# Routing the q and k stacks through DRAM, and the layer norm's pass on VectorE, in an attention and mixture-of-experts kernel

## The chip, the cores and the metric

The kernel runs on one core of one Trainium2 chip. The metric is the device time of one execution in microseconds; of several runs the median counts. An execution's time stands beside its span, which goes from the first to the last instruction that the profile shows.

## What is computed

A layer over x of 8 batches x 1024 tokens x 512 channels in float32: a layer norm, attention with 16 heads of 32 channels over it, a mixture of 32 experts with one expert per token and a capacity of 320, and the sum of all.

```python
xn = _layernorm(x, axis=-1)
# attention on xn
q = (x @ Wq.T + bq).reshape(b, H, s, D)      # k, v alike; H = 16, D = 32
mask = (j >= i - W_SIZE) & (j < i + W_SIZE)  # W_SIZE = 128
qk = jnp.einsum('bhid,bhjd->bhij', q, k)
scores = jnp.where(mask, qk, 0.0) * scale    # outside the band a score is 0, not left out
probs = jax.nn.softmax(scores, axis=-1)
out = jnp.einsum('bhij,bhjd->bhid', probs, v).transpose(0, 2, 1, 3).reshape(b, s, e)
# experts on xn: top-1 routing, then silu(g) * u and the down product per expert
x = x + _L0_attn_ref(xn, ...) + _L0_ffn_ref(xn, ...)
```

The reshape to (b, H, s, D) does not split the channels: a head is 64 consecutive tokens' rows of 512 channels, read as 1024 positions of 32. So a quarter of a batch (256 tokens) holds four whole heads.

## The kernel before

The attention goes over 32 quarters (8 batches of 4), each of 256 tokens and four heads, and each quarter is worked through in 8 steps T of 128 positions. While quarter q's scores are worked on, q+1 is projected and q+2 is normalised. Every engine has its own program, written out by hand in the order of its steps, and waits on semaphores; a `wait_ge` stops all that is queued behind it on that engine. After the attention come the experts, which the change leaves as they are.

Float32 products are made of a rounded part (hi) and its remainder (lo). For the scores, q and k are each stacked on 96 partitions, three rows of 32 channels: q as hi, lo, hi, and k as hi, hi, lo, so that one product of 96 rows sums hi x hi, lo x hi and hi x lo. Channels of the projection lie on 128 partitions (four blocks of 32 channels) by 256 tokens, so each block of 32 partitions has to move to its place in the stack: 16 blocks c of 32 channels, 256 tokens each. Those moves are what the change is about. The way of q and k in quarter q:

- TensorE: `project(q+1, which, f)` in steps T = 0 to 3, two of 128 channels in each: q in T = 0 and 1, k in T = 2 and 3.
- ScalarE: `stage_out` (L629) brings each with its bias into `stage`; it waits until the transfers that read the last content have landed (for k those of q, for q those of the k before).
- GpSimd: `stage_split` (L1189, L1191) makes hi and lo in `stage`.
- SP: `move(q+1, which, half)` in T = 0 to 3 (L1364) sends eight parts of 64 KB, each a block of 32 partitions with two blocks c, from `stage` to the stack, hi and lo; `double` (L1374) copies the hi row to the stack's second hi row, for q in T = 2 and for k in T = 5, once all parts have landed.
- GpSimd: `copy_q` (L1202) in T = 4 to 7 casts a quarter of `q_land` into `qn` each.
- TensorE: `scores` (L386) of the next quarter's first step are issued in T = 7 and wait for the k stack and the first cast of q.

Beside it GpSimd makes the Newton steps for the layer norm's 1/sqrt in T = 3 (L1152 to L1158), the layer norm's pass over a tile of 128x512 in T = 4 and 5 (`layer_norm`, L1168), the residual sum in T = 6 and 7 (L1173), normalises attention rows in T = 1 and 5 (L1222) and at the end of a step makes a late add (L1232): the attention's finished rows plus stored x + xn. Late adds come in one batch after its last quarter: one a step, from T = 7 of the batch's last quarter to T = 6 of the next batch's first. SP fetches for them: `late_load` (L1401) in each step waits, since there is one buffer (three for the last batch), for the late add of the same step, and `late_store` (L1409, L1410) waits for that add too and writes two copies of the rows. Within SP's step the order is double, fetch of v, late load, move, store of v, stores of the normalised tiles (`norm_out`), loads of x, late store.

VectorE masks scores and takes row maxima (L915), copies one of the turned weight tiles out of PSUM each step (L926), takes the layer norm's statistics in T = 2 (`norm_stats`, `norm_scale`), and does the routing (`choose` in T = 2 with the one-hot passes of L866, `place` in T = 4) and the far part's sums in T = 1 and 5. TensorE turns the normalised tiles in T = 7 (`turn_x`, L300) for the projection of the quarter after the next.

Ahead of the loop a prologue does the same for quarter 0 and the tiles of quarter 1 in a written order: on GpSimd Newton, two passes, two residual sums, eight splits, Newton, two passes, four casts of q, two residual sums.

## Time and profile before

| | us |
|---|---|
| median of 3 runs | 2415.31 |
| lowest and highest run | 2411.37, 2416.14 |
| the profiled execution's own time | 2414.24 |
| its span | 2412.5 |
| TensorE busy | 2281.1 (95%) |
| VectorE busy | 1608.2 (67%) |
| ScalarE busy | 1500.4 (62%) |
| GpSimd busy | 1576.8 (65%) |

In the span, the prologue ends at about 71 us, the attention's loop goes on to about 1600 and the experts fill the rest. The profile is of one execution. Rows name a line of the kernel, the engine (PE is TensorE with PEld its weight loads, DVE VectorE, ACT ScalarE, POOL GpSimd, SPq SP's queue), the operation, and the tiles out<-in. A bracket in a timeline is the engine's idle time just before, and who ended it. A granted clock of 1.00 is 2.4 GHz and 0.50 is 1.2 GHz. The DMA share is the mean busy share of the 16 DMA engines, and packets in flight side by side can take it above 1. A quarter is counted here from one start of `router_products` (step T = 0) to the next.

### The profile page before, as it was taken

The page shows a single profiled execution, that of the slowest core. Times are in us where ns is not written, and L with a number is a line of the kernel's source. Part 1 is how long each engine was busy: PE and PEld are TensorE (multiplying, and loading weights), DVE is VectorE, ACT ScalarE, POOL GpSimd, SP SyncE. Part 2 cuts the span into 40 slices and gives each one's busy share as a digit, 9 for nine tenths or more (in the row PEclk, how much of TensorE's full clock was granted, in tenths as well). Part 3 has the DMA queues.
Part 4 walks back from the last instruction along what each step waited for, and adds up shares of the span by engine and source line. Part 5 has one row for each costly group of instructions (what it writes and reads, how often), then busy time and mean ns, then how long its engine had stood idle before and what let it go on. Part 6 is the DMA issues. An engine that isn't in the chain of part 4 may idle for free.

```text
span 2412.5 us, 54870 instructions
## 1 busy us (share of the span) xinstructions
PE 2281.1 (95%) x19764; PEld 2014.2 (83%) x19764; DVE 1608.2 (67%) x4247; ACT 1500.4 (62%) x4302; POOL 1576.8 (65%) x1885
## 2 busy tenths in 40 slices
PE   5999999999999999999999999978999999999998
PEld 4888878888888888888887888857889898989897
DVE  3777767777777767777777787775555555555543
ACT  2677767777777767777776776773444444444442
POOL 6566765676666766676677666626767666666663
PEclk8999999999999999999999999988999999999999
DMA  5545665665575575576566557447656565656561
GB/s 158 121 122 119 188 153 125 162 169 131 140 207 120 126 210 123 123 189 154 123 161 174 131 139 198 109 127 252 221 193 216 177 226 180 210 180 212 184 209 54
DMA packets 359119, 393.05 MB, mean 163 GB/s; under 512 B 170686, under 2 KB 236350, under 8 KB 356800
## 3 DMA queue, kind: packets, MB, share of 16 engines
q1 hardware_dynamic: 336832, 339.30, 51.4%
q0 software_dynamic: 22016, 50.24, 6.2%
q8 instruction: 158, 2.59, 0.5%
q14 instruction: 113, 0.93, 0.1%
HBM read 196.50 MB, written 105.01 MB: 125 GB/s over the span
## 4 chain that ended last, share of the span: by engine, by line
PE 73%; ACT 7%; SPq 5%; DVE 5%; POOL 4%; issue 3%; DMA 3%; POOLq 0%; ACTq 0%; DVEq 0%
PE p_proj L314 14%; PE p_score L541 9%; PE p_turn L541 9%; PE p_turn L400 8%; PE p_proj L563 7%; PE p_proj L324 6%; PE p_score L386 5%; PE p_att L417 4%; ACT prob L660 4%; SPq L1364 4%; PE p_att L563 4%; PE p_misc L366 2%; DVE prob L915 2%; PE p_misc L514 2%; PE p_misc L437 1%
## 5 line engine op out<-in xcount | busy, mean ns | idle before, releaser
L915 DVE CUSTOM_DVE_ANT_0 prob<-p_score,mask 128x384 f32<-128x384 f32 x768 | 581.1, 831 | 193.4 <-PE p_score L386 186.1
L660 ACT ACTIVATE prob<-prob,neg_max 128x384 f32<-128x384 f32 (+1 forms) x1024 | 595.1, 582 | 16.6
L400 PE MATMUL p_turn<-ident,prob 128*128 128x128 f32 x2816 | 440.9, 280 | 34.5 <-ACT prob L660 34.5
L400 PEld LDWEIGHTS p_turn<-ident,prob 128*128 128x128 f32 x2816 | 335.2, 143 | 77.1 <-ACT prob L660 43.5
L314 PE MATMUL p_proj<-xt,wt 128*128 128x256 f32 x3072 | 387.7, 282 | 8.7 <-DVE xt L833 5.7
L314 PEld LDWEIGHTS p_proj<-xt,wt 128*128 128x128 f32 x3072 | 380.0, 190 | 14.7 <-issue 13.5
L674 ACT ACTIVATE probT<-p_turn 128x512 f32<-128x512 f32 x448 | 262.7, 587 | 150.4 <-PE p_turn L400 150.4
L386 PE MATMUL p_score<-ks,qn 96*128 96x384 f32 (+1 forms) x1024 | 310.4, 379 | 35.7 <-DMA ks<-ks 23.4
L1189 POOL CAST stage<-stage 128x256 fp32r<-128x256 f32 x256 | 101.6, 397 | 365.6 <-ACT stage L629 365.1
L1202 POOL CAST qn<-q_land 96x1024 fp32r<-96x1024 f32 x128 | 258.4, 2021 | 0.0
L541 PE MATMUL p_score<-xe,wsplit 128*128 128x320 f32 x1536 | 253.9, 315 | 3.7 <-DVE hid L1032 2.3
L737 ACT ACTIVATE wsplit<-wraw 128x2048 fp32r<-128x2048 f32 x96 | 180.0, 1908 | 119.2 <-PE p_att L563 118.4
L541 PE MATMUL p_turn<-xe,wsplit 128*128 128x320 f32 x1536 | 247.0, 310 | 0.0
L541 PEld LDWEIGHTS p_score<-xe,wsplit 128*128 128x128 f32 x1536 | 232.1, 190 | 8.7 <-DVE hid L1032 2.7
L1284 POOL TENSOR_TENSOR wsplit<-wraw,wsplit 128x2048 fp32r<-128x2048 f32 x32 | 156.2, 4882 | 126.1 <-ACT wsplit L737 126.1
L541 PEld LDWEIGHTS p_turn<-xe,wsplit 128*128 128x128 f32 x1536 | 231.6, 188 | 0.0
L755 ACT ACTIVATE hparts<-hid 128x320 fp32r<-128x320 f32 x128 | 60.4, 472 | 270.3 <-DVE hid L1032 270.3
L386 PEld LDWEIGHTS p_score<-ks,qn 96*128 96x128 f32 x1024 | 162.2, 195 | 59.0 <-DVE row_max L915 19.4
L417 PE MATMUL p_att<-probT,vn 128*32 128x128 f32 x5632 | 209.9, 280 | 0.0
L1015 DVE TENSOR_TENSOR wsplit<-wraw,wsplit 128x2048 fp32r<-128x2048 f32 x64 | 149.9, 2343 | 79.6 <-ACT wsplit L737 79.6
L1191 POOL TENSOR_TENSOR stage<-stage 128x256 fp32r<-128x256 f32 x256 | 187.8, 734 | 20.5
L324 PE MATMUL p_proj<-wt,xt 128*128 128x512 f32 x768 | 191.2, 398 | 3.2 <-issue 3.2
(136 smaller groups left out, 4075.2 us busy)
## 6 DMA issues: line engine op xcount, KB each, us to landing
q_land<-stage SPq DMA_DIRECT2D x512, 64.0 KB, 2.0
ks<-stage SPq DMA_DIRECT2D x512, 64.0 KB, 2.1
wraw<-in_L_ffn_w_gate SPq DMA_DIRECT2D x32, 1024.0 KB, 5.7
wraw<-in_L_ffn_w_up SPq DMA_DIRECT2D x32, 1024.0 KB, 6.7
wraw<-in_L_ffn_w_down SPq DMA_DIRECT2D x32, 1024.0 KB, 5.1
res<-in_L_attn_x SPq DMA_DIRECT2D x64, 256.0 KB, 3.1
sum_rows<-res SPq DMA_DIRECT2D x64, 256.0 KB, 3.1
xn_rows<-xn SPq DMA_DIRECT2D x64, 256.0 KB, 3.1
```

The lines of the kernel that those rows point to most:

```text
L314: m = e.matmul(p_proj[:, r, 0:QT], wt[:, which, a, k, f * P:(f + 1) * P], xt[:, b, k, :], start=i == 0, stop=i == 3 * KT - 1)
L324: m = e.matmul(p_proj[:, t, :], xt[:, a, k, t * P:(t + 1) * P], wt[:, 2, b, k, :], start=i == 0, stop=i == 3 * KT - 1)
L386: e.matmul(p_score[:, g % 2, 0:CH * nj * TT], qn[:, row + T * TT:row + (T + 1) * TT, :].rearrange("p t c -> p (t c)"), ks[q % 2][:, :, row ...
L400: m = e.transpose(p_turn[:, n % 2, g * P:(g + 1) * P], prob[:, (s * QH + g) % SR, jj * P:(jj + 1) * P], ident[:])
L417: m = e.matmul(p_att[g * D:(g + 1) * D, col:col + P], vn[:, q % 2, first + jj, g * D:(g + 1) * D], probT[:, turn_no[s, jj] % PR, g * P:(g ...
L541: m = e.matmul(bank[:, n % 2, 0:CAP], wsplit[:, i % RS, a, k, f * P:(f + 1) * P], xe[:, x_ % 2, b, k, :], start=j == 0, stop=j == 3 * KT - 1)
L563: m = e.matmul(ybank[n % 3][0:wd, :], hparts[:, a, f, r * P:r * P + wd], wsplit[:, i % RS, b, f, :], start=j == 0, stop=j == 3 * KT - 1)
L660: a = e.activation(prob[:, slot, 0:wd], prob[:, slot, 0:wd], ACT.Exp, bias=neg_max[:, par, T, g:g + 1], scale=SCALE, accum_out=row_sum[:, ...
L674: e.activation(probT[:, n % PR, :], p_turn[:, n % 2, :], ACT.Copy).then_inc(s_turned[0], 1)
L915: e.tensor_tensor_reduce(prob[:, slot, 0:CH * wd].rearrange("p (t c) -> p c t", c=CH), p_score[:, g % 2, 0:CH * wd].rearrange("p (c t) -> ...
L1191: e.tensor_tensor(lo.bitcast(F32R), lo, hi, ALU.subtract).then_inc(s_plo, 1)
L1202: e.tensor_copy(dst[:, :, cut, :], src[:, :, cut, :]).then_inc(s_copy, 1)
```

## The change

In DRAM there is a new tensor `qk_rows`, with hi and lo of every channel side by side, and `stage` is laid out so that hi and lo of one channel block are neighbours. SP puts each half (two channel blocks, hi and lo, 512 KB in rows of 2 KB) into `qk_rows` in one transfer in T = 0 to 3, and gets each stack with three transfers of 512 KB, one for each row of 32 partitions, in pieces of 1 KB: that of q in T = 2 and that of k in T = 4 (the copy of k was in T = 5). The gets wait until both puts have landed. `stage_out` waits for a put where it waited for eight parts. The layer norm's pass moves from GpSimd's steps 4 and 5 to VectorE's, between the step's second masked scores and the copy of the turned weights; in the prologue it follows `norm_scale` at both places.

```diff
+    qk_rows = nc.dram_tensor("qk_rows", [2, E, 2, QT], F32, kind="Internal").ap()
...
-        stage = sb1("stage", [P, 2, KT, QT])
+        stage = sb1("stage", [P, KT, 2, QT])
...
         def landing(q, which):
-            return (q_land, s_q, 0, 1, 2) if which == 0 else (ks[q % 2], s_k[q % 2], 0, 2, 1)
+            return (q_land, s_q, 48 * (q + 1)) if which == 0 else (ks[q % 2], s_k[q % 2], 48 * (q // 2 + 1))
...
                 if which:
-                    w.wait_ge(s_q[half], 128 * (q + 1))
+                    w.wait_ge(s_put[0][half], 16 * (q + 1))
                 elif q:
-                    w.wait_ge(s_k[(q - 1) % 2][half], 128 * ((q - 1) // 2 + 1))
+                    w.wait_ge(s_put[1][half], 16 * q)
...
+            def layer_norm(tt):
+                q, j = divmod(tt, TPQ)
+                w.wait_ge(s_newton, 12 * (q + 1))
+                if q:
+                    w.wait_ge(s_xturn, tt - TPQ + 1)
+                    w.wait_ge(s_xnst[j], 16 * q)
+                    w.wait_ge(s_resadd, tt - TPQ + 1)
+                e.tensor_scalar(xn[:, j, :], res[:, tt % XR, :], moments[:, j, 0:1], rstd[:, j:j + 1], ALU.subtract,
+                                ALU.mult).then_inc(s_xn, 1)
...
                         norm_scale(q + 2)
+                    if T in (4, 5):
+                        layer_norm((q + 2) * TPQ + T - 4)
                 if s < NS:
                     turned(s)
...
             norm_scale(0)
+            for tt in range(TPQ):
+                layer_norm(tt)
             weights_lo(0)
...
             norm_scale(1)
+            for tt in range(TPQ, 2 * TPQ):
+                layer_norm(tt)
             for t in range(TPQ):
                 v_add(0, t)
...
                     if T == 3:
                         newton_steps(q + 2)
-                    if T in (4, 5):
-                        layer_norm((q + 2) * TPQ + T - 4)
...
-            def move(q, which, half):
-                dst, landed, hi_row, lo_row, _ = landing(q, which)
+            def put(q, which, half):
                 w.wait_ge(s_plo, 2 * KT * q + KT * which + 2 * half + 2)
+                if q:
+                    _, landed, n = landing(q - 1, which)
+                    w.wait_ge(landed, n)
+                e.dma_start(qk_rows[which, 2 * half * P:(2 * half + 2) * P].rearrange("(f p) a t -> p f (a t)", p=P),
+                            stage[:, 2 * half:2 * half + 2].rearrange("p f a t -> p f (a t)")).then_inc(
+                                s_put[which][half], 16)
+
+            def get(q, which):
+                dst, landed, _ = landing(q, which)
+                for half in range(2):
+                    w.wait_ge(s_put[which][half], 16 * (q + 1))
                 if which == 0:
                     w.wait_ge(s_copy, 4 * q)
                 elif q >= 2:
                     w.wait_ge(s_score, (q - 1) * NT * QH)
-                for part, row in ((0, hi_row), (1, lo_row)):
-                    for c4 in range(4):
-                        e.dma_start(
-                            dst[row * D:(row + 1) * D, 8 * half + c4:8 * half + c4 + 5:4, :].bitcast(F32),
-                            stage[c4 * D:(c4 + 1) * D, part, 2 * half:2 * half + 2, :],
-                        ).then_inc(landed[half], 16)
-
-            def double(q, which):
...
+                for row, part in enumerate(((0, 1, 0), (0, 0, 1))[which]):
+                    e.dma_start(dst[row * D:(row + 1) * D, :, :].bitcast(F32),
+                                qk_rows[which, :, part, :].rearrange("(c d) t -> d c t", d=D)).then_inc(landed, 16)
...
                     if T == 2:
-                        double(q + 1, 0)
-                    if T == 5:
-                        double(q + 1, 1)
+                        get(q + 1, 0)
+                    if T == 4:
+                        get(q + 1, 1)
...
                     if T < 4:
-                        move(q + 1, T // 2, T % 2)
+                        put(q + 1, T // 2, T % 2)
...
-            for half in range(2):
-                move(0, 0, half)
-            double(0, 0)
-            for half in range(2):
-                move(0, 1, half)
-            double(0, 1)
+            for which in range(2):
+                for half in range(2):
+                    put(0, which, half)
+                get(0, which)
```

## Rows read from the trace of the kernel before

**Rows 1.** one ordinary quarter, then long ones: length, PE busy, clock, DMA share, GB/s

```profile
213.10:260.50 47.40, 46.23 (x474) 1.00 0.55 129
...
260.50:314.10 53.60, 47.56 (x474) 0.94 0.77 223
456.60:508.80 52.20, 47.22 (x475) 0.97 0.76 222
...
sum 372.30, PE 334.09; mean PE 47.73
```

**Rows 2.** TensorE's waits, 72 to 1535: total us, times, longest

```profile
PE p_score L386 <- DMA ks<-ks: 23.4, 5, 5.1
PE p_score L386 <- POOL qn L1202: 7.8, 2, 4.0
```

**Rows 3.** timeline, TensorE, end of a long quarter: start, us, what [idle before]

```profile
300.55 0.60 PE L300 MATMUL p_proj<-ident,xn 128*128 128x128 f32 x4
306.23 0.77 PE L386 MATMUL p_score<-ks,qn 96*128 96x256 f32 x2 [5.08 <-DMA ks<-ks]
```

**Rows 4.** timeline, SP's queue, the same long quarter

```profile
282.40 7.12 SPq L1364 DMA_DIRECT2D ks<-stage  x8
...
291.19 5.07 SPq L1364 DMA_DIRECT2D ks<-stage  x8
...
298.98 0.56 SPq L1374 DMA_DIRECT2D ks<-ks  x1
```

**Rows 5.** timeline, GpSimd, the same long quarter: late adds

```profile
272.61 1.30 POOL L1232 TENSOR_TENSOR ao<-ao,late 128x512 f32<-128x512 f32 x1
...
287.22 1.28 POOL L1232 TENSOR_TENSOR ao<-ao,late 128x512 f32<-128x512 f32 x1
```

**Rows 6.** timeline, SP's queue, an ordinary quarter

```profile
222.55 6.27 SPq L1364 DMA_DIRECT2D q_land<-stage  x8
...
244.90 0.56 SPq L1374 DMA_DIRECT2D ks<-ks  x1
```

**Rows 7.** timeline, GpSimd, the same ordinary quarter

```profile
235.28 0.74 POOL L1191 TENSOR_TENSOR stage<-stage 128x256 fp32r<-128x256 f32 x1
...
239.20 2.03 POOL L1202 CAST qn<-q_land 96x1024 fp32r<-96x1024 f32 x1
```

**Rows 8.** DMA issues: count, KB each, median us to landing

```profile
ks<-ks SPq DMA_DIRECT2D x32, 512.0 KB, 4.3
v_rows<-stage_v SPq DMA_DIRECT2D x32, 512.0 KB, 2.8
```

**Rows 9.** stretches of part transfers, of the k copy, after a stall

```profile
219.00:221.00 2.00, 2.00 (x17) 1.00 0.48 107
246.00:248.00 2.00, 2.00 (x35) 1.00 1.27 262
305.00:310.00 5.00, 3.77 (x20) 0.50 1.03 389
```

**Rows 10.** timeline, VectorE, step 4 of the ordinary quarter

```profile
240.65 0.67 DVE L926 COPY probT<-p_turn 128x512 f32<-128x512 f32 x1
241.77 0.84 DVE L915 CUSTOM_DVE_ANT_0 prob<-p_score,mask 128x384 f32<-128x384 f32 x1 [0.45 <-PE p_score L386]
```

**Rows 11.** timeline, TensorE, the same place

```profile
244.90 0.60 PE L386 MATMUL p_score<-ks,qn 96*128 96x384 f32 x2
```

**Rows 12.** groups of GpSimd: xcount | busy us, mean ns | idle before

```profile
L1168 POOL TENSOR_SCALAR xn<-res,moments,rstd 128x512 f32<-128x512 f32 x64 | 134.2, 2097 | 1.8
```

**Rows 13.** timeline, GpSimd, prologue

```profile
48.55 4.14 POOL L1168 TENSOR_SCALAR xn<-res,moments,rstd 128x512 f32<-128x512 f32 x2
52.64 7.49 POOL L1202 CAST qn<-q_land 96x1024 fp32r<-96x1024 f32 x4
```

**Rows 14.** timeline, VectorE, prologue

```profile
58.34 3.05 DVE L866 TENSOR_SCALAR onehot<-ex_iota,top_f 128x32 bf16<-128x32 f32 x2
```

**Rows 15.** timeline, TensorE, prologue

```profile
61.45 0.21 PE L358 MATMUL p_misc<-onehot,tri 128*128 128x32 bf16 x1 [7.79 <-DVE onehot L866]
```

More of the change, by code:

```diff
@@ L227, in build @@
         s_projv, s_vadd, s_vst = sem("s_projv"), sem("s_vadd"), sem("s_vst")
-        s_q = [sem(f"s_q{i}") for i in range(3)]
-        s_k = [[sem(f"s_k{i}{j}") for j in range(3)] for i in range(2)]
+        s_q, s_k = sem("s_q"), [sem(f"s_k{i}") for i in range(2)]
+        s_put = [[sem(f"s_put{i}{j}") for j in range(2)] for i in range(2)]
         s_v = [sem(f"s_v{i}") for i in range(2)]
@@ L379, in scores @@
                 w.wait_ge(s_copy, 4 * q + T // 2 + 1)
-                for half in range(2):
-                    w.wait_ge(s_k[q % 2][half], 128 * (q // 2 + 1))
-                w.wait_ge(s_k[q % 2][2], 16 * (q // 2 + 1))
+                w.wait_ge(s_k[q % 2], 48 * (q // 2 + 1))
                 w.wait_ge(s_whi, 3 * KT)
@@ L625, in stage_out @@
                 if which:
-                    w.wait_ge(s_q[half], 128 * (q + 1))
+                    w.wait_ge(s_put[0][half], 16 * (q + 1))
                 elif q:
-                    w.wait_ge(s_k[(q - 1) % 2][half], 128 * ((q - 1) // 2 + 1))
-                e.activation(stage[:, 1, f, :], p_proj[:, f % 2, 0:QT], ACT.Identity,
+                    w.wait_ge(s_put[1][half], 16 * q)
+                e.activation(stage[:, f, 1, :], p_proj[:, f % 2, 0:QT], ACT.Identity,
                              bias=bias[:, which, f:f + 1]).then_inc(s_pout, 1)
@@ L1186, in stage_split @@
                 n = 2 * KT * q + KT * which + f
-                hi, lo = stage[:, 0, f, :], stage[:, 1, f, :]
+                hi, lo = stage[:, f, 0, :], stage[:, f, 1, :]
                 w.wait_ge(s_pout, n + 1)
@@ L1193, in copy_q @@
             def copy_q(q, j):
-                for half in range(2):
-                    w.wait_ge(s_q[half], 128 * (q + 1))
-                w.wait_ge(s_q[2], 16 * (q + 1))
+                w.wait_ge(s_q, 48 * (q + 1))
                 if q:
@@ L1298, in pool_program @@
             for tt in range(TPQ):
-                layer_norm(tt)
-            for tt in range(TPQ):
                 residual(tt)
@@ L1305, in pool_program @@
             newton_steps(1)
-            for tt in range(TPQ, 2 * TPQ):
-                layer_norm(tt)
             for j in range(4):
@@ L1361, in move @@
                     w.wait_ge(s_score, (q - 1) * NT * QH)
-                for part, row in ((0, hi_row), (1, lo_row)):
-                    for c4 in range(4):
-                        e.dma_start(
-                            dst[row * D:(row + 1) * D, 8 * half + c4:8 * half + c4 + 5:4, :].bitcast(F32),
-                            stage[c4 * D:(c4 + 1) * D, part, 2 * half:2 * half + 2, :],
-                        ).then_inc(landed[half], 16)
-            def double(q, which):
-                dst, landed, hi_row, _, again = landing(q, which)
-                n = q + 1 if which == 0 else q // 2 + 1
-                for half in range(2):
-                    w.wait_ge(landed[half], 128 * n)
-                e.dma_start(dst[again * D:(again + 1) * D, :, :].bitcast(F32),
-                            dst[hi_row * D:(hi_row + 1) * D, :, :].bitcast(F32)).then_inc(landed[2], 16)
+                for row, part in enumerate(((0, 1, 0), (0, 0, 1))[which]):
+                    e.dma_start(dst[row * D:(row + 1) * D, :, :].bitcast(F32),
+                                qk_rows[which, :, part, :].rearrange("(c d) t -> d c t", d=D)).then_inc(landed, 16)
             def store_v(q):
@@ L1461, in sp_program @@
                 load_x(tt + TPQ)
-            for half in range(2):
-                move(0, 0, half)
-            double(0, 0)
-            for half in range(2):
-                move(0, 1, half)
-            double(0, 1)
+            for which in range(2):
+                for half in range(2):
+                    put(0, which, half)
+                get(0, which)
             store_v(0)
```

9 lines of the change are left out of this document (removed).

## The prediction

> **What bounds the kernel now.** Three views were read: quarter by quarter how long the attention takes and how busy TensorE is, then who ended TensorE's waits, then the order of time on SP's queue and GpSimd around one such wait. An ordinary quarter is 47.40 us long with TensorE at work for 46.23 of them at full clock, so TensorE is its bound, and nothing that this change touches can shorten it by more than the missing 1.2 us. Seven quarters, the first of each batch from the second on, are longer: 372.3 us together [rows 1], which is 372.3 - 7 x 47.4 = 40.5 us too much. That is the stock that this change can win. The waits say what ends them: the second copy of k (5 times) or the cast of q (2 times), each some 4 to 5 us long [rows 2].
>
> The order of time shows why. In the quarter from 260.5 TensorE is ready for the next quarter's first scores at 300.55 + 0.60 = 301.15 and gets them at 306.23 [rows 3]. The k stack's last copy was issued at 298.98, because SP spends 7.12 and 5.07 us on issuing the two halves of k (about 0.63 us a transfer) and has to wait in between for the late adds [rows 4], which GpSimd makes at the end of its steps [rows 5]. In an ordinary quarter that copy is issued at 244.90, the end of the step before being far off [rows 6]. So the long quarters are bound by a chain SP - GpSimd - SP, not by TensorE, and each of their stalls is paid twice: after it the clock is 0.50 (1.2 GHz) for 5 us, with 3.77 us of matmuls in them [rows 9], which loses some 1.9 us.
>
> **Part 1: fewer issues, more bytes.** Per quarter 32 part transfers and two copies go, four puts (2 MB) and six gets (3 MB) come. SP's issuing falls from 34 x 0.63 = 21 us to 10 x 0.6 = 6 us; no row shows the issue of a get, and with up to 1.0 us for each (the part transfers that issue slowest) it would be 10 us. The 15 us saved matter only in the seven quarters. What comes in their place is transfer time. A get of 512 KB into 32 partitions looks most like the copy of k, which moves 262 GB/s [rows 9] and lands in 4.3 us [rows 8]: 2.0 us of moving and 2.3 fixed. Three of them (1.57 MB) take G = 6.0 us of moving, so 8.3 from the issue. The bounds of G: 1.57 MB at 389 GB/s, the loads and stores across 128 partitions, is 4.0; at the pace of the 1 KB pieces of the part transfers (107 GB/s at a share of 0.48, so 223 at full share) it is 7.05 [rows 9]. I take 6.0, since the destination is that of the k copy.
>
> The Trainium skill (SBUF — State Buffer, "Door 1: The DMA port swizzle") speaks against the change here: 32 partitions reach 8 of 16 ports, 189 GB/s at 1 MiB. The trace's 262 GB/s into 32 partitions [rows 9] is above that, so the row decides; with 189 G would be 8.3, the first rival.
>
> *Ordinary quarter.* The second put of q can go when SP's second q move starts now, 222.55 [rows 6], lands like v_rows 2.8 us later [rows 8], 225.4, and the gets land at 233.7. GpSimd's first cast of q starts at 239.20 [rows 7]: 5.5 us of cover. For k the last split ends at 235.28 + 0.74 = 236.0 [rows 7], the put lands at 238.9, the gets at 247.2; the scores want it 40.65 us after the quarter's start as in [rows 3], at 253.75: 6.5 us of cover. G could double here. Cost nothing, gain nothing.
>
> *Long quarter* (times of the one from 260.5). SP issues the late load of a step only after GpSimd's late add of it, as both use one slot, and the put stands behind it. Late add of T=1 ends at 272.61 + 1.30 = 273.9 [rows 5]; late load, put of q's second half at 274.3; it lands 2.8 + 0.7 us later (256 KB of late load ahead at 389 GB/s), 277.8. SP waits for that, issues the gets of q, and they land at 277.9 + 2.3 + G = 286.2. The late load of T=2, queued behind them, lands 0.7 later, 286.9. The late add of T=3 needs it, and also GpSimd, which is free at 287.22 [rows 5]; it ends at 288.5. Only then SP gets past the late load of T=3 and puts the second half of k (288.9), which has been split for 4 us. It lands at 292.4, the gets of k at 292.5 + 8.3 = 300.8, against 301.15 wanted: no stall, with 0.3 us to spare. Beyond G = 6.3 both sets of gets count, and k lands at 288.5 + 2G: with 7.05 at 302.6, a stall of 1.45, and if the clock falls after it 1.9 more. So 0 to 3.4 us stay of each long quarter's 5.8; I take 0.7, because the value of G is near its knee. Gain 40.5 - 7 x 0.7 = 35.6.
>
> **Part 2: the layer norm's pass.** GpSimd loses 2.10 us a pass, two passes a quarter [rows 12]; it was ahead in ordinary quarters, and in long ones this lets the cast of q and the late adds of T=4 and T=5 come sooner. On VectorE the pass is bounded above by the 0.67 us of its copy of 128x512 [rows 10], below by half of that. Added waits: the pass stands in steps 4 and 5 ahead of the copy of the turned weights, and waits for GpSimd's Newton steps, done when the cast starts at 239.20 [rows 7], 1.45 us before VectorE gets there (240.65). But a second wait is in the trace: in the prologue two passes on 32 columns take 3.05 us on VectorE [rows 14] while GpSimd's casts run (52.64 to 60.13 [rows 13]), more than 0.84 for 384 columns [rows 10]. So such passes wait until GpSimd's instruction ends. In step 4 that is the end of the cast, 239.20 + 2.03 = 241.23. The pass ends by 241.9, the copy by 242.6, the next masked scores by 243.4 instead of 242.6; TensorE wants them free at 244.90 [rows 11]: 1.5 us of cover. In step 5 GpSimd waits itself for VectorE's far part. Cost nothing.
>
> **Part 3: the prologue.** Layer norm of tiles 2 and 3 holds GpSimd from 48.55 for 4.14 us, then the casts of q run to 60.13 [rows 13], VectorE's one-hot passes end behind them, and TensorE waits 7.79 us, to 61.45 [rows 15]. Without the passes on GpSimd the casts start some 4 us sooner and the one-hot passes follow. Against that, VectorE's passes on tiles 2 and 3 now wait behind the Newton steps and casts themselves, and the v additions are queued behind them. 1 to 7 us of gain; I take 4.
>
> **Sum.** 2412.5 us of span - 35.6 - 4 = 2372.9, and 1.7 lie around the span in this execution (2414.2, 1.1 below the median of the runs): 2375 rounded.
>
> **Rivals.** *First, the chain grows as long as the old one.* With G = 8.3 k lands at 288.5 + 16.6 = 305.1, a stall of 3.95 instead of 5.08 with the same fall of the clock: 7 x 1.1 + 4 = 12 us, 2402. For it: the long quarter already moves 223 GB/s at a share of 0.77 [rows 1] and gets 2 MB more. Against it: 262 GB/s were seen into 32 partitions. *Second, VectorE's pass waits for a whole cast each time*: 240.65 + 2.03 + 0.67 = 243.35, copy to 244.0, two masked scores to 245.6, half a microsecond after TensorE would have taken the second; 0.5 x 30 quarters = 15 us, 2390. It needs VectorE to lose the race at a cast's start, and in the trace it comes 1.45 us into it. The Trainium skill (SBUF — State Buffer, "SBUF: two separate sides") has the wait as an exclusive lock for a whole instruction; the one-hot rows agree. *Third, slower:* the gets take so long that k lands later than now, from G = 8.9 on (288.5 + 2G = 306.23), because a late load queued behind q's gets holds the late add, and that SP's put of k, so every microsecond counts twice. With G = 11 k lands at 310.5, 4.3 later than now, seven times: 2414 + 30 - 4 = 2440. For it speaks only that no get is in the trace.
>
> **How the numbers follow.** Forecast 0.63, chain as long 0.12 (2402), VectorE's wait 0.11 (2390), slower 0.09 (2440), nothing gained at all 0.05. The forecast's own ends: all 40.5 and 7 of the prologue give 2367, G of 7.05 with falls of the clock gives 2414 - 40.5 + 24 - 4 = 2394. The range goes from 2365 to 2406, which takes in the first two rivals and the third not. 0.2% is 4.8 us, about what a measurement of this kernel can tell from no change. Faster by more: the forecast, the second rival, and most of the first, 0.84; same 0.06; slower 0.10.
>
> **What would show it.** Right: the seven quarters between 47.4 and 49 us at clock 1.00, no wait of TensorE for the stack of k above 2 us, SP's queue issuing the gets of k some 8 us ahead of the need, gets landing 8 to 9 us after the first issue, first one-hot some 4 us sooner. Wrong: gets at 11 us or more, waits of TensorE for ks in the same quarters, or new waits for VectorE's masked scores or copies in every quarter, which would be the second rival. An ordinary quarter longer than 47.5 us would upset the sum most, since it counts thirty times.

## The result, and the profile after

The changed kernel takes 2425.83 us (median of 5 runs, 2419.73 to 2429.33) against 2415.31 before (5 runs, 2411.37 to 2416.14): a ratio of 1.0044, interval 1.0032 to 1.0056. It is slower by 0.44%, and 2375 was forecast. The profiled execution shown here took 2419.73 us with a span of 2417.9; it is the fastest of the five, so it shows 5.5 us of the loss where the medians show 10.5.

First the quarters, as in [rows 1]. The windows of the kernel after: an ordinary quarter, two of the seven long ones, and the sum of the seven. Columns: length, PE busy, PEld, DVE, ACT, POOL, granted clock, DMA share, GB/s.

```profile
204.80:252.96 48.16, 46.71 (x475) 40.69 (x474) 39.27 (x118) 36.40 (x120) 27.98 (x46) 1.00 0.71 168
...
252.87:304.93 52.06, 48.22 (x474) 41.75 (x473) 43.11 (x118) 36.54 (x120) 33.40 (x49) 0.97 0.85 244
...
646.54:701.16 54.62, 50.03 (x474) 42.98 (x473) 43.30 (x118) 36.83 (x120) 33.33 (x49) 0.94 0.83 233
...
sum 371.05, PE 341.73 PEld 294.48 DVE 302.93 ACT 256.93 POOL 228.72; mean PE 48.82 PEld 42.07 DVE 43.28 ACT 36.70 POOL 32.67
```

Two things are to be seen. The seven long quarters are as long as they were, 371.05 for 372.30. And the ordinary quarter, which was to stay at 47.4, is 48.1 nearly everywhere (one took 48.96; the loop's first is some 0.7 us shorter, before as after). By the quarters' starts the whole account is: the loop begins 10.3 us sooner (61.08 for 71.36), the seven long quarters give 1.3, the 23 ordinary ones together cost 16.2, the experts behind the loop 0.7; the sum is +5.3, and the spans differ by 5.4.

TensorE's waits in the loop, as in [rows 2] (total us, times, longest):

```profile
PE p_score L385 <- issue: 11.8, 7, 3.3
PE p_score L385 <- DVE row_max L924: 9.8, 32, 0.6
PE p_turn L399 <- DVE probT L935: 7.3, 7, 1.1
```

The first line is the wait for the k stack in the seven long quarters; its releaser has no record here, and the transfers' own records show the last get of k landing just before each. Before, the two rows of [rows 2] made 31.2 us of this wait, and now it is 11.8; but two waits on VectorE are new: one of 0.3 us in every quarter, and one of about 1 us in the long ones.

**The ordinary quarter.** Timelines of VectorE, of GpSimd and of TensorE in the quarter from 204.8:

```profile
232.33 0.88 DVE L822 TENSOR_SCALAR xn<-res,moments,rstd 128x512 f32<-128x512 f32 x1
...
235.70 1.75 DVE L946 TENSOR_TENSOR den<-n_out,e_out 128x16 f32<-128x16 f32 x1
...
239.74 0.54 DVE L822 TENSOR_SCALAR xn<-res,moments,rstd 128x512 f32<-128x512 f32 x1
```

```profile
235.40 2.00 POOL L1205 CAST qn<-q_land 96x1024 fp32r<-96x1024 f32 x1
241.56 0.76 POOL L1225 TENSOR_TENSOR ao<-far_e,rden 128x128 f32<-128x128 f32 x2 [4.17 <-DVE far_e L957]
```

```profile
239.94 0.39 PE L385 MATMUL p_score<-ks,qn 96*128 96x256 f32 x1 [0.28 <-DVE row_max L924]
```

The passes themselves are cheap: 0.88 us in step 4, 0.54 in step 5. What waits is `den`, the product of two tiles of 16 columns that goes into the far part's denominator (the expectations below call it the denominator's sum): issued at 235.70, while GpSimd's cast of q has run since 235.40, it ends with that cast, at 237.45. Behind it on VectorE stand the addition of v and two masked scores, and TensorE runs out of scores at 239.66. In the kernel before, VectorE's and GpSimd's timelines at the same place (30.7 us into the quarter from 213.1) are

```profile
243.76 0.19 DVE L937 TENSOR_TENSOR den<-n_out,e_out 128x16 f32<-128x16 f32 x1
```

```profile
243.81 2.14 POOL L1168 TENSOR_SCALAR xn<-res,moments,rstd 128x512 f32<-128x512 f32 x1
```

There `den` got in 0.05 us ahead of GpSimd's pass; now VectorE's own pass makes it 0.2 us later in its quarter (30.90 for 30.66), and the cast, which takes the place of GpSimd's pass, starts 0.1 sooner (30.60 for 30.71). The race is lost by 0.30 us and costs the rest of the cast. GpSimd then idles for 4.17 us, so it had all the time to come later. The Trainium skill (SBUF — State Buffer, "SBUF: two separate sides") names this case: a VectorE operation with two SBUF inputs and a GpSimd operation that reads SBUF lock each other out for a whole instruction. The rows agree with it, 0.19 us against 1.75.

**The long quarter.** SP's queue, GpSimd, VectorE and TensorE in the quarter from 252.9, as in [rows 3 to 5]:

```profile
270.29 1.38 SPq L1370 DMA_DIRECT2D q_land<-qk_rows  x3
...
282.71 0.32 SPq L1397 DMA_DIRECT2D late<-sum_rows  x1
283.07 0.73 SPq L1357 DMA_DIRECT2D qk_rows<-stage  x1
...
286.53 1.40 SPq L1370 DMA_DIRECT2D ks<-qk_rows  x3
```

```profile
281.38 1.30 POOL L1235 TENSOR_TENSOR ao<-ao,late 128x512 f32<-128x512 f32 x1 [2.38 <-DMA late<-sum_rows]
...
287.13 1.32 POOL L1235 TENSOR_TENSOR ao<-ao,late 128x512 f32<-128x512 f32 x1
288.36 2.07 POOL L1205 CAST qn<-q_land 96x1024 fp32r<-96x1024 f32 x1
```

```profile
287.01 3.72 DVE L822 TENSOR_SCALAR xn<-res,moments,rstd 128x512 f32<-128x512 f32 x1
```

```profile
291.47 0.63 PE L399 MATMUL p_turn<-ident,prob 128*128 128x128 f32 x4 [0.93 <-DVE probT L935]
...
294.97 0.60 PE L301 MATMUL p_proj<-ident,xn 128*128 128x128 f32 x4
297.04 0.48 PE L385 MATMUL p_score<-ks,qn 96*128 96x256 f32 x2 [1.46 <-issue]
```

This is the chain of the prediction, link by link: gets of q, late load queued behind them, late add waiting for it, late load of the next step, put of k, gets of k. Measured from each long quarter's start, SP issues k's gets at 34.4 us (median of seven) where the copy of k was issued at 39.4, but they land at 45.7, where that copy landed at 45.25. Five microseconds were won in issuing and spent in transfer. In the same quarter VectorE's pass of step 5, issued at 287.01, takes 3.72 us: it ends behind GpSimd's late add and the cast that follows, both shown above. The 0.93 us of TensorE is that. In five of the seven long quarters this wait is 1.04 to 1.08 us long, and the clock falls to 0.50 behind it and ahead of the wait for k, so not every fall in the table below follows a wait for k.

**The transfers**, as in [rows 8, 9]: the page's DMA issues of the kernel after (count, KB, median us from each one's own issue to its landing), then a stretch of gets, and, of the kernel before, the copy of k over 3 us.

```profile
qk_rows<-stage SPq DMA_DIRECT2D x128, 512.0 KB, 4.0
q_land<-qk_rows SPq DMA_DIRECT2D x96, 512.0 KB, 7.5
ks<-qk_rows SPq DMA_DIRECT2D x96, 512.0 KB, 7.1
```

```profile
233.00:239.00 6.00, 6.00 (x57) 5.01 (x56) 5.93 (x12) 4.12 (x13) 4.00 (x3) 1.00 1.10 205
```

```profile
246.00:249.00 3.00, 3.00 (x40) 2.58 (x35) 3.00 (x10) 2.97 (x11) 2.99 (x2) 1.00 0.96 215
```

The gets move 205 GB/s over this stretch, and the last of three lands 9.8 to 12.0 us after the first issue (median 10.1 for k, 10.4 for q, over the loop's quarters). The 262 GB/s of [rows 9] were a window of 2 us into which the starts of all 32 packets of the copy fell, but these are packets of 16 KB that take some 1.25 us each, and half of them end behind the window; over 3 us it is 215, with the first packets of the next transfer in it. From the start of its first packet to the end of its last, this copy took 2.75 us, which is 191 GB/s; the median of all 32 copies is 2.67 us, 196 GB/s. Reckoned in the same way, the gets of an ordinary quarter take 8.3 us (k) and 8.4 us (q) by the median, 187 to 191 GB/s. So the gets hardly move slower than the copy that the prediction compared them with.

**The prologue**, as in [rows 13, 15]: GpSimd, then TensorE.

```profile
41.99 8.02 POOL L1205 CAST qn<-q_land 96x1024 fp32r<-96x1024 f32 x4
```

```profile
52.97 0.21 PE L359 MATMUL p_misc<-onehot,tri 128*128 128x32 bf16 x1 [3.58 <-DVE onehot L875]
```

The casts of q start 10.65 us sooner, and TensorE's gap for the one-hot passes is 3.58 us for 7.79.

### The profile page after: what moved, and what is told of

The parts are those of the page before. It is cut to its first block, busy times and chain, and to the rows that moved or that the text cites. A ratio compares the mean times of both kernels' runs of the same rounds, so it can differ in the third digit from the quotient of the medians.

```text
span 2417.9 us, 54039 instructions
## 1 busy us (share of the span) xinstructions
PE 2296.1 (95%) x19764; PEld 2013.9 (83%) x19764; DVE 1699.2 (70%) x4311; ACT 1506.9 (62%) x4302; POOL 1443.2 (60%) x1821
## 4 chain that ended last, share of the span: by engine, by line
PE 72%; DVE 15%; ACT 6%; issue 6%; DMA 1%; POOL 0%; SPq 0%; DVEq 0%; POOLq 0%
PE p_proj L315 15%; PE p_turn L540 9%; PE p_score L540 9%; PE p_turn L399 8%; PE p_proj L562 7%; DVE prob L924 7%; PE p_score L385 5%; PE p_att L416 4%; PE p_att L562 4%; ACT prob L659 3%; PE p_proj L325 3%; PE p_misc L367 2%; DVE den L946 2%; PE p_misc L513 2%; PE p_misc L337 1%
## 5 line engine op out<-in xcount | busy, mean ns | idle before, releaser
L315 PEld LDWEIGHTS p_proj<-xt,wt 128*128 128x128 f32 x3072 | 378.0, 189 | 15.3 <-issue 15.3
L385 PE MATMUL p_score<-ks,qn 96*128 96x384 f32 (+1 forms) x1024 | 319.7, 382 | 26.3 <-DVE row_max L924 12.6
L1225 POOL TENSOR_TENSOR ao<-far_e,rden 128x128 f32<-128x128 f32 x256 | 94.3, 399 | 208.2 <-DVE far_e L957 208.2
```

The lines of the kernel that those rows point to most:

```text
L315: m = e.matmul(p_proj[:, r, 0:QT], wt[:, which, a, k, f * P:(f + 1) * P], xt[:, b, k, :], start=i == 0, stop=i == 3 * KT - 1)
L385: e.matmul(p_score[:, g % 2, 0:CH * nj * TT], qn[:, row + T * TT:row + (T + 1) * TT, :].rearrange("p t c -> p (t c)"), ks[q % 2][:, :, row ...
```

## The experiments

Theory: the ordinary quarters lose 0.65 us each to `den` behind the cast, and the long ones gain nothing because the gets take longer than was reckoned, on a chain on which they stand twice. Rivals: the transfers disturb the ordinary quarters as well; VectorE simply has too much work; the chain in the long quarters is GpSimd's or SP's order and not the transfers. All results at once, the medians against the kernel before on the same chip. The issue of k's first get (or copy) and the landing of the last are counted from the long quarter's start, medians of the seven, from the records of the transfers; "clock" is the time at a granted 0.50 between 100 and 1535 us. The column of ordinary quarters leaves out the loop's first and the one of 48.96 us in after. The kernels e7, e9 and e11 compute other scores and have one execution each; after and e10, the same kernel, are 3.4 us apart in their long quarters.

| kernel | us, runs | ratio, interval | ordinary quarter | seven long | k issued, landed | clock 0.50 |
|---|---|---|---|---|---|---|
| before | 2415.31 | | 47.42–47.53 | 372.3 | 39.4, 45.3 | 37.5 |
| after | 2425.83, 5 | 1.0044 [1.0032, 1.0056] | 48.05–48.17 | 371.0 | 34.4, 45.7 | 30.7 |
| e1_dma_only | 2425.12, 5 | 1.0044 [1.0030, 1.0059] | 47.41–47.54 | 379.3 | 34.0, 45.9 | 37.5 |
| e2_norm_only | 2426.41, 4 | 1.0052 [1.0036, 1.0069] | 48.05–48.18 | 374.5 | 39.0, 45.1 | 41.0 |
| e3_cast_later | 2412.91, 10 | 0.9995 [0.9986, 1.0005] | 47.44–47.56 | 377.1 | 33.9, 45.2 | 37.5 |
| e4_put_first | 2398.90, 4 | 0.9934 [0.9917, 0.9951] | 48.04–48.18 | 350.1 | 31.4, 43.4 | 0 |
| e5_put_cast | 2390.08, 4 | 0.9888 [0.9869, 0.9908] | 47.44–47.56 | 355.3 | 31.8, 43.3 | 13.6 |
| e6_load_first | 2421.76, 10 | 1.0030 [1.0019, 1.0041] | 48.05–48.19 | 373.7 | 34.5, 45.3 | 30.7 |
| e7_contig | 2409.35, 1 | | 48.05–48.19 | 361.9 | 33.8, 44.7 | 10.2 |
| e8_three | 2411.16, 12 | 0.9989 [0.9980, 0.9998] | 47.44–47.55 | 371.3 | 33.6, 44.9 | 34.1 |
| e9_wide | 4040.53, 1 | | 92.25–101.78 | 756.2 | | |
| e10_after_again | 2425.33, 7 | 1.0046 [1.0032, 1.0060] | 48.06–48.20 | 374.4 | 34.1, 45.8 | 23.9 |
| e11_wide2 | 2397.81, 1 | | 48.03–48.38 | 348.0 | 33.0, 42.5 | 6.8 |

**One part alone: the transfers, with the pass back on GpSimd.**

```diff
@@ step of VectorE
-                    if T in (4, 5):
-                        layer_norm((q + 2) * TPQ + T - 4)
@@ step of GpSimd
+                    if T in (4, 5):
+                        layer_norm((q + 2) * TPQ + T - 4)
... and the same in the prologue
```

> The changed kernel with the layer norm's pass put back on GpSimd, in the loop and in the prologue: the transfers' part alone. Port theory (the ordinary quarter grew from 47.4 to 48.15 us because GpSimd, rid of the pass, starts its second cast of q sooner, and VectorE's sum for the denominator, 128x16, waits for that cast): ordinary quarters are 47.4 to 47.5 us again. Transfer theory (the gets and puts slow something in every quarter): they stay at 48.1. Long quarters by either: a wait of TensorE for k of 1.5 to 3.5 us with a fall of the clock, so 51 to 52 us each. Total by the port theory about 2395 us plus what of the prologue's 10 us belongs to the pass, by the other about 2412.

The ordinary quarters are those of before, to 0.02 us: 2 MB of puts and 3 MB of gets a quarter cost them nothing. The long ones were to gain and became longer. The sum of the seven, and TensorE's waits:

```profile
sum 379.27, PE 334.87 PEld 296.69 DVE 273.64 ACT 255.05 POOL 262.81; mean PE 47.84 PEld 42.38 DVE 39.09 ACT 36.44 POOL 37.54
```

```profile
PE p_score L385 <- issue: 37.6, 7, 6.4
```

Waits of 4.5 to 6.4 us, longer than those of before (3.8 to 5.1) and than the 1.5 to 3.5 expected, with the gets landing at 45.9 us. That part of the forecast fell with the transfers alone, whatever VectorE does.

**The other part alone: the pass on VectorE, with the old transfers.** The kernel before, with the diff's `layer_norm` on VectorE.

```diff
@@ step of VectorE, the kernel before
+                    if T in (4, 5):
+                        layer_norm((q + 2) * TPQ + T - 4)
@@ step of GpSimd
-                    if T in (4, 5):
-                        layer_norm((q + 2) * TPQ + T - 4)
... and the same in the prologue
```

> The kernel before with only the layer norm's pass moved to VectorE, in the loop and in the prologue: the other part alone. Port theory: ordinary quarters are about 48.1 us, the denominator's sum on VectorE takes about 0.9 us in the mean instead of 0.2, and the total is 2415 + 23 x 0.7 = 2430 us less what the pass gives in the prologue. Transfer theory: ordinary quarters stay at 47.4 to 47.5 us and the total is 2405 to 2415.

The 48.1 us of the ordinary quarter come with this part, and with it alone. Its gain in the prologue is 5.9 us (the loop starts at 65.4); the transfers alone gave 1.3 there (70.0), and both together 10.3.

**GpSimd normalises before its second cast.** Step 5 of GpSimd in another order, nothing else: the cast no longer starts where VectorE wants `den`.

```diff
+                if T == 5 and q < NQ:
+                    normalize(s - 2)
                 if ahead and T >= 4:
                     copy_q(q + 1, T - 4)
...
-                if T == 1 and 0 < q <= NQ or T == 5 and q < NQ:
+                if T == 1 and 0 < q <= NQ:
                     normalize(s - 2)
```

> The changed kernel with one swap on GpSimd: in step 5 it normalises first and makes the second cast of q after that, so that the cast cannot run beside VectorE's denominator. Nothing else is touched. Port theory: ordinary quarters 47.4 to 47.6 us, the denominator's sum back near 0.2 us, total about 16 us below the changed kernel (2403 where that one has 2420). Transfer theory: 48.1 us as in the changed kernel, total the same within 3 us.

The ordinary quarters are back at 47.5 us, 14.8 of the 16.2 us, with both passes still on VectorE: its load is not the cause, the race is. The groups of `den` between 72 and 1535 us (xcount | busy, mean ns), of the kernel before, of after, of the pass alone, and of this one; all four hold 59 instructions:

```profile
L937 DVE TENSOR_TENSOR den<-n_out,e_out 128x16 f32<-128x16 f32 x59 | 10.8, 183 | 0.0
```

```profile
L946 DVE TENSOR_TENSOR den<-n_out,e_out 128x16 f32<-128x16 f32 x59 | 54.4, 923 | 0.0
```

```profile
L947 DVE TENSOR_TENSOR den<-n_out,e_out 128x16 f32<-128x16 f32 x59 | 46.2, 783 | 0.0
```

```profile
L946 DVE TENSOR_TENSOR den<-n_out,e_out 128x16 f32<-128x16 f32 x59 | 16.9, 286 | 0.0
```

What is left of `den` above before's is of the long quarters; from 100 us on no `den` of an ordinary quarter waits. The time fell by 13 us and not by the 15 that the ordinary quarters give, since the long ones took some back: with TensorE no longer held up by VectorE beforehand, the one wait for k became longer (32.8 us in all for 11.8), and the clock was at 0.50 for 37.5 us in place of 30.7.

**SP puts q and k ahead of the late load.** This takes one link out of the chain: the put no longer waits for the late add of its own step.

```diff
+                if ahead and T < 4:
+                    put(q + 1, T // 2, T % 2)
                 late_load(s)
                 if ahead:
-                    if T < 4:
-                        put(q + 1, T // 2, T % 2)
                     if T == 6:
```

> The changed kernel with one swap on SP's queue: in steps 0 to 3 the put is issued ahead of the late load, which waits for GpSimd's late add. Chain theory (in the seven long quarters k comes late because the put of its second half stands behind a wait for the late add, which itself waits for a late load queued behind the gets of q): the gets of k are issued 2 us or more sooner in those quarters, TensorE's wait for k falls from 1 to 3 us to under 0.5 and the clock does not fall; each long quarter is 2 to 4 us shorter, the total 14 to 25 us below the changed kernel; ordinary quarters stay at 48.1. Rival (the gets are slow only because the transfer engines are full in these quarters): k lands as late as before the swap and the total is the same within 4 us.

```profile
275.70 0.37 SPq L1357 DMA_DIRECT2D qk_rows<-stage  x1
282.86 0.32 SPq L1397 DMA_DIRECT2D late<-sum_rows  x1
...
283.69 0.43 SPq L1406 DMA_DIRECT2D base_rows<-ao  x1
284.24 1.76 SPq L1370 DMA_DIRECT2D ks<-qk_rows  x3
```

```profile
252.76:303.27 50.51, 46.88 (x475) 40.54 (x473) 43.27 (x118) 36.55 (x120) 31.86 (x49) 1.00 0.84 239
...
sum 350.13, PE 328.11 PEld 283.92 DVE 298.44 ACT 255.28 POOL 224.22; mean PE 46.87 PEld 40.56 DVE 42.63 ACT 36.47 POOL 32.03
```

The upper rows are SP's queue in the quarter from 252.8, the lower ones the windows of that quarter and of all seven. The second put of k goes 7 us sooner, its gets 3.0 us sooner after the quarter's start (31.4 for 34.4), and k lands 2.3 us sooner. That is worth 20.9 us over the seven quarters: the waits for k fall to 1.5 us and less (not under the 0.5 expected), and the clock doesn't fall once, so that TensorE's busy time in them is 13.6 us shorter (328.11 for 341.73). So the put behind the late load was on the path that sets the end of the long quarters, as the prediction had it. What holds the gets now is mostly the put's own landing: issued 22.9 us into each long quarter, by the transfers' records it takes 8.0 to 8.7 us to land behind q's gets, the other put and the late stores, and in six of the seven the gets of k go 0.05 us behind that landing. In the quarter shown it lands at 284.02, and the late stores end 0.1 us after it. So a late load that came sooner would have had little left to give here, which bears on the edit of all three below.

**Both edits together.** The diffs of the last two.

> Both swaps at once: SP puts ahead of the late load, GpSimd normalises in step 5 ahead of its second cast. Port and chain theory together: ordinary quarters 47.4 to 47.6 us, which is 15 us over the loop; in the long quarters VectorE's delay of 0.7 to 1.4 us goes as well, so TensorE comes that much sooner to the wait for k, which grows from 1.3 to 2 to 3 us, with or without a fall of the clock. Total 2380 to 2394 us, 5 to 19 below the put alone (2399). If the two swaps did not add, the total would stay within 4 us of 2399.

2390.08 us, 1.1% below the kernel before, is the best version. The ordinary quarters gain what they gained alone; the long ones give back 5 of the 21 us: again TensorE comes sooner to the wait for k (1.7 to 3.2 us), and the clock falls after four of the seven.

**In step 2 the late load goes ahead of q's gets.** It takes the other link out: the late load that the chain wants is no longer queued behind 1.5 MB.

```diff
                     if T == 2:
+                        late_load(s)
                         get(q + 1, 0)
...
-                late_load(s)
+                if not (ahead and T == 2):
+                    late_load(s)
```

> The changed kernel with one swap on SP's queue in step 2: the late load is issued ahead of the three gets of q. Chain theory: in the long quarters GpSimd's late add of step 3 waits 2.4 us for a late load queued behind those gets; that wait goes, the put of k's second half and the gets of k come about 2.4 us sooner, TensorE's wait for k falls under 1 us and the clock seldom falls, total 8 to 20 us below the changed kernel (2425). Rival: the late add was not what held the put, and the total is the same within 4 us. Ordinary quarters stay at 48.1 us by either.

A miss: some 4 us against after, and none in the long quarters. The late add of step 3 does come without waiting, and yet k's gets are issued at 34.5 us as before. Holding q's gets for the late add of step 2 sends them later, and the put of k, issued 27.8 us into the quarter from 254.4 (30.2 in after), now queues behind them and takes 6.9 us to land (282.18 to 289.06) in place of 3.5.

```profile
282.18 0.43 SPq L1357 DMA_DIRECT2D qk_rows<-stage  x1
...
289.06 1.38 SPq L1370 DMA_DIRECT2D ks<-qk_rows  x3
```

**All three edits.** The diffs of e5 and of e6 in one.

> All three swaps: puts ahead of late loads, in step 2 the late load ahead of the gets of q, the second cast behind the normalising. Chain and port theory: ordinary quarters 47.4 to 47.6 us; in long quarters the gets of k are issued at least as soon as with the put swap alone and TensorE waits under 2 us for k; total 2375 to 2388 us, ratio to the kernel before 0.983 to 0.989. If the transfer engines are simply full in the long quarters, the wait for k stays at 2 to 3 us with falls of the clock and the total is that of the two swaps.

A clear miss, and the most telling one: adding to the best version the edit that should have freed it costs 21 us. SP's queue in the quarter from 250.4:

```profile
268.58 0.32 SPq L1399 DMA_DIRECT2D late<-sum_rows  x1
269.01 1.43 SPq L1372 DMA_DIRECT2D q_land<-qk_rows  x3
270.54 0.63 SPq L1359 DMA_DIRECT2D qk_rows<-stage  x1
...
273.33 0.62 SPq L1359 DMA_DIRECT2D qk_rows<-stage  x1
277.78 0.32 SPq L1399 DMA_DIRECT2D late<-sum_rows  x1
...
284.82 1.38 SPq L1372 DMA_DIRECT2D ks<-qk_rows  x3
```

The gets of q go at 18.6 us into the quarter (15.3 in e5, at 269.78 with its start at 254.50), and after the late load at 277.78 nothing but the put's landing holds the gets of k, to 284.82. A put that lands in 4.0 us by the median took 11.4 here (10.4 to 11.4 in the seven, 8.1 to 9.8 in e5), behind 1.5 MB of gets, 0.5 MB of the other put and 0.5 MB of late stores. It is issued 22.9 us into the quarter in both, so what differs is when the gets ahead of it were issued. Both bands of the expectation were missed: TensorE waits 2.6 to 5.4 us for k. Once the put no longer waits on SP, the long quarter's chain is one of transfers that queue behind each other.

**What paces the gets: the pieces of 1 KB?** Each get reads 16 KB in one piece for each partition.

```diff
-                    e.dma_start(dst[row * D:(row + 1) * D, :, :].bitcast(F32),
-                                qk_rows[which, :, part, :].rearrange("(c d) t -> d c t", d=D)).then_inc(landed, 16)
+                    rows = qk_rows[which].rearrange("(d c) a t -> d (c a t)", d=D)
+                    e.dma_start(dst[row * D:(row + 1) * D, :, :].bitcast(F32).rearrange("d c t -> d (c t)"),
+                                rows[:, part * CH * QT:(part + 1) * CH * QT]).then_inc(landed, 16)
```

> The changed kernel with the gets reading 16 KB of DRAM in one piece per partition in place of 16 pieces of 1 KB, so q and k come out in a wrong order and the scores are of other products; bytes, destinations, waits and order of issue are unchanged. It asks why three gets take 10.0 us from the first issue to the last landing (190 GB/s while they run) and not the 8.3 of the prediction. If the pieces of 1 KB cost it: the last lands 8.0 to 8.5 us after the first issue, 250 GB/s or more. If the 32 partitions written cost it: 9.5 to 10.5 us and some 190 GB/s, as with small pieces.

The stretch that answers to the one of after:

```profile
233.00:239.00 6.00, 6.00 (x57) 4.98 (x55) 5.93 (x13) 3.85 (x13) 3.83 (x3) 1.00 0.93 197
```

197 GB/s (188 to 194 from the first packet to the last, by the median of the ordinary quarters) and a last landing after 9.8 us for q and 10.0 for k (medians; 10.4 and 10.1 in after): the size of the pieces is not what makes them slow. The few tenths that it does give let k land 1.1 us sooner in the long quarters, 44.7 for 45.7, and they are 9 us shorter together.

**Their destination of 32 partitions?** First one transfer of 1.5 MB into 96 partitions, reading the same 16 KB three times.

```diff
... in place of the three, with the counts that are waited for
+                rows = qk_rows[which].rearrange("(d c) a t -> d (c a t)", d=D)[:, 0:CH * QT]
+                e.dma_start(dst[:, :, :].bitcast(F32).rearrange("d c t -> d (c t)"),
+                            rows.unsqueeze(0).broadcast_to([3, D, CH * QT])).then_inc(landed, 16)
```

> The changed kernel with one transfer of 1.5 MB into all 96 partitions of a stack, in place of three of 512 KB into 32 each; all three rows of a stack read the same 16 KB a partition of the DRAM tensor, so the scores are other ones. It asks what sets the pace of the gets, some 200 GB/s: their destination of 32 partitions, or the reading from DRAM in general. If the destination: 96 partitions take the same bytes in clearly less, and the get lands 5.5 to 8 us after its issue where the last of three landed 9.9 to 10.2 after the first one's; waits for the k stack in the long quarters fall below 1 us and the time by 5 to 15 us. If the reading from DRAM (or the memory's other traffic): it lands after 9 us or more and the time stays within 5 us of the changed kernel.

It took 4040.53 us and answers another question. While the get ran, the window shows this:

```profile
340.00:350.00 10.00, 10.00 (x78) 8.45 (x79) 8.58 (x24) 6.92 (x23) 0.00 (x0) 1.00 0.19 52
```

A share of 0.19 is 3 of 16 engines: this transfer, whose outermost count is 3, seems to be dealt out to three. The second form has two transfers of 768 KB, each into 96 partitions.

```diff
... in place of the three, with the counts that are waited for
+                rows = qk_rows[which].rearrange("(d c) a t -> d (c a t)", d=P)
+                for c in range(0, CH, 8):
+                    e.dma_start(dst[:, c:c + 8, :].bitcast(F32).rearrange("d c t -> d (c t)"),
+                                rows[0:96]).then_inc(landed, 16)
```

> The changed kernel with each stack got in two transfers of 768 KB into 96 partitions (8 KB a partition in one piece), in place of three of 512 KB into 32; both read the same rows, so the scores are other ones. The single transfer of 1.5 MB was spread over 3 of the 16 engines (share 0.19 while it ran), so it did not answer what sets the pace of the gets. If it is their destination of 32 partitions, the second of the two lands 5.5 to 8 us after the first one's issue, where the last of three lands 9.9 to 10.2 after it, and the time is 2405 to 2418. If it is the reading from DRAM or the other traffic, it lands after 9 us or more and the time stays within 5 us of the changed kernel.

```profile
234.00:239.00 5.00, 5.00 (x30) 4.18 (x29) 4.97 (x9) 3.22 (x11) 4.40 (x4) 1.00 1.01 255
```

```profile
sum 347.98, PE 330.15 PEld 286.59 DVE 292.86 ACT 255.44 POOL 228.14; mean PE 47.16 PEld 40.94 DVE 41.84 ACT 36.49 POOL 32.59
```

The same bytes move at 255 GB/s over this stretch; from the first packet to the last it is 217 for k and 225 for q (medians of the ordinary quarters), where after has 187 to 191. The second transfer lands 8.8 us (k) and 8.7 (q) after the first issue (medians) in place of 10.1 and 10.4. Neither band of the expectation was hit. The form is faster, but the destination, the size of the pieces (8 KB), the number of transfers and the source (the same 768 KB read twice) changed together, so the part of the destination is not shown by itself. What this does to the time is the stronger finding: in the long quarters q's gets are 1.6 us shorter and k's 1.8, k lands 3.3 us sooner (42.5 for 45.7), and the seven quarters are 23 us shorter. The time of both sets of gets counts there.

**The changed kernel once more.** The same file.

> The changed kernel as it is, for a second profiled execution. The one shown is 5.5 us above the one of the kernel before, while the medians stand 10.5 apart. If the rest lies in the long quarters: an execution of 2424 to 2428 has ordinary quarters of 48.05 to 48.18 and a loop that starts at 61 as shown, and its seven long quarters sum to 375 to 378 where those shown sum to 371.0. If it lies in the move from the attention to the experts: the seven sum to 370 to 373 and the stretch after the loop is 882 to 885 where 878.4 is shown.

Its profiled execution took 2421.73 us, below the 2424 to 2428 that the expectation was for, so neither of its two bands is tested. The ordinary quarters are the same, and the seven long ones take 3.4 us more than in the first, at 374.4; the stretch after the loop is 877.5. As far as two executions tell, the spread between them lies in the long quarters.

## Why the prediction was wrong

**The term mis-sized: G in part 1.** The step that failed is "I take 6.0, since the destination is that of the k copy", with its "262 GB/s". The window counted 16 long packets whole that ended behind it, and the rate read from it was more than a third above that of the copy itself (262 for 191 GB/s, from the first packet to the last). With 205 GB/s, 1.57 MB take 7.7 us, and the last of the gets lands 10.1 to 10.4 us after the first issue in place of 8.3. In the long quarters, where late loads and stores pass too, it is 11.3 (34.4 to 45.7). Put into the prediction's own formula, 288.5 + 2G, the landing of 45.7 us after the start (306.2 in its quarter) asks for a G of 8.9, which is just the point from which its third rival, the slower one, begins. The formula was right in its links: issue of q's gets at 17.4 us into the quarter as worked out (270.29 - 252.87), late add of step 3 at 28.5 for 26.7, gets of k at 34.4 for 32.0, landing at 45.7 for 40.3. Two legs of gets, and each too short by some 2 to 3 us. So the gain of 35.6 us became 1.3. The Trainium skill (SBUF — State Buffer, "Door 1: The DMA port swizzle") gives 189 GB/s for 32 partitions at 1 MiB; the trace's 187 to 191 of after, and the 205 of its window, stand close to it, and it was a bad reading that overruled it. The bounds, 4.0 and 7.05, didn't hold the value either. The prediction's own signs of being wrong came: gets at 11 us in the long quarters, a new wait for masked scores in every quarter, and ordinary quarters over 47.5 us.

**The step that failed: part 2's "Cost nothing."** The mechanism was named (a pass on VectorE waits until GpSimd's instruction ends), and the passes were sized well: 0.88 and 0.54 us against 0.67 at most plus a wait of 0.6. But only the moved instruction was followed through its new place, and not the other instructions of VectorE that read two tiles of SBUF, nor what GpSimd starts sooner where the pass is gone. "GpSimd waits itself for VectorE's far part" was true, and the cast stands ahead of that wait. `den` then pays 1.5 us more, and the 23 ordinary quarters are 0.7 us longer each, 16.2 us in all (in the quarter shown 0.28 of it is TensorE's wait, the rest lies in its busy time, whose ends are modelled). e3 shows the cause by taking 14.8 us of it away; the other 1.4 us stay open. The second rival had the right sort of wait and nearly the right price (15 us), at the wrong instruction, and reckoned with 30 quarters where 23 are ordinary ones.

**Part 3, too small.** 10.3 us for 4 (1 to 7). Only the second pair of passes, 4.14 us, was counted; the two before the splits of quarter 0 stand on GpSimd's way to the casts as well. e2 shows 5.9 for the pass, e1 1.3 for the transfers. That the two together give 3 more stays open, and it may be spread: the kernels e3 to e6, e8 and e10 have the same prologue, and their loops start at 60.9 to 65.2 us.

**Right:** ordinary quarters don't feel the transfers (e1); the long ones are bound by SP's and GpSimd's order around the late loads (e4 takes 20.9 us out of them by moving the puts); both sets of gets count on it (e11). By the prediction's own steps with the measured sizes: 2414.2 - 10.3 - 1.3 + 16.2 + 0.7 = 2419.5 for the profiled execution's 2419.7. The six microseconds by which the median is above that execution were not seen in a profile; e10's, 2.0 us slower, has 3.4 us more in its long quarters.

## What to carry to other kernels

A transfer's rate is read over a window that holds its last packet's end as well, and a transfer on a chain that it passes twice is sized from the slow side. When work moves between GpSimd and VectorE, list every VectorE instruction with two SBUF inputs near each GpSimd instruction that now starts at another time: an operation on 16 columns waited 1.5 us for a cast here. A put that must be early belongs ahead of any wait that is not its own, and each transfer brought forward delays those queued behind it.

## What the runs showed of the hardware

- An instruction of 0.19 us lost a race by 0.30 us and took 1.75; the one won in the kernel before was won by 0.05 us. Whether moving VectorE's pass of step 4 behind `den` alone would win it back wasn't tried.
- A pass on VectorE lost to two GpSimd instructions in a row: it took 3.72 us across a late add and a cast, where one in an ordinary quarter took 0.54. It was issued 0.12 us ahead of that late add, while GpSimd still had another instruction under way.
- The length of a wait didn't tell whether the clock would fall. In e4 it stayed at 1.00 through seven long quarters, with waits for VectorE's copy of up to 1.09 us and for k of up to 1.54. In after it fell to 0.50 in five of the seven behind waits for VectorE's copy of 1.04 to 1.08 us, ahead of any wait for k. In e5, without the waits for the copy, waits for k of 2.0 to 3.2 us were followed by falls of 3.41 us in four quarters, those of 1.7 to 1.8 us in the other three by none; in e7 one of 2.48 us was followed by none.
- One transfer with an outermost count of 3 ran at 52 GB/s and a share of 0.19, and took the kernel from 2426 to 4041 us.
